# Second edge phase of a graph kernel: score terms summed by TensorE, one exponential more on ScalarE

## What was changed

In the second edge phase, TensorE takes the nine parts of a tile's own and relation terms as nine products of one column each into one column of `psA`, 36 a group in place of 12 of three columns, and VectorE's sum over the parts goes. ScalarE takes a second exponential, of the negative score, and VectorE multiplies with it in place of a reciprocal. In `edge_phase`, VectorE's additions stand in front of and between the score's steps (the first one ahead of them where the score has three steps), and the payload comes ahead of the one-hots of a later group, in both phases. What the first phase does at its end on VectorE comes one step earlier. Before the mixture of experts, half of the slot marks is made by ScalarE, and TensorE takes that half first.

```diff
@@ -1231,20 +1231,23 @@
                     nxt, now, last = (locate(s, dyn, d) for d in (2, 0, -2))
                     if last is not None:
                         tiles = tiles_of(last)
-                    for j, score in enumerate(post["score"]):
-                        if now is not None:
-                            score(dve, v, now, rows, psA, sc, S, fetched)
-                        if last is not None and j < units:
-                            add(last, tiles, j)
+                    for j in range(units):
+                        if j == 0 and last is not None and len(post["score"]) < units:
+                            add(last, tiles, 0)
+                        if now is not None and j < len(post["score"]):
+                            post["score"][j](dve, v, now, rows, psA, sc, S, fetched)
+                        if last is not None:
+                            k = j + units - len(post["score"])
+                            if k < units:
+                                add(last, tiles, k)
+                    if now is not None:
+                        for payload in post["payload"]:
+                            payload(dve, v, now, rows, psA, sc, oh, S)
                     if nxt is not None:
                         onehots(nxt)
-                    if now is not None:
-                        post["payload"][0](dve, v, now, rows, psA, sc, oh, S)
-                    if now is not None and len(post["payload"]) > 1:
-                        post["payload"][1](dve, v, now, rows, psA, sc, oh, S)
+                    if s == GROUPS[l] and post.get("dve_after"):
+                        post["dve_after"](dve)
                 pipeline(dve, 2, 2, step, post.get("dve_besides", ()))
-                if post.get("dve_after"):
-                    post["dve_after"](dve)
 
             @block.scalar
             def _(act):
@@ -1315,13 +1318,20 @@
                             back(pe, S["payload"], g, 2)
                         hold(pe, "pe")
                         for t in range(TPG):
-                            out = psA[:, r % 2, t * 3 * heads:(t + 1) * 3 * heads]
-                            ins = pe.matmul(out, ohT[:, r % 2, t, :], seen[:, :, bass.ds(g * units + t // tpu, 1)]
-                                            .rearrange("p k a -> p (k a)"), start=True, stop=(l == 0))
-                            if l:
-                                pe.matmul(out, ohR[:, r % 2, 0, t, :], relcol[:, 0, :], start=False, stop=False)
-                                ins = pe.matmul(out, ohR[0:R - P, r % 2, 1, t, :], relcol[0:R - P, 1, :], start=False,
-                                                stop=True)
+                            u = g * units + t // tpu
+                            if l == 0:
+                                ins = pe.matmul(psA[:, r % 2, t * terms:(t + 1) * terms], ohT[:, r % 2, t, :],
+                                                seen[:, :, bass.ds(u, 1)].rearrange("p k a -> p (k a)"),
+                                                start=True, stop=True)
+                                continue
+                            out = psA[:, r % 2, t:t + 1]
+                            for k in range(terms):
+                                pe.matmul(out, ohT[:, r % 2, t, :], seen[:, k, bass.ds(u, 1)], start=(k == 0), stop=False)
+                            for k in range(terms):
+                                pe.matmul(out, ohR[:, r % 2, 0, t, :], relcol[:, 0, k:k + 1], start=False, stop=False)
+                            for k in range(terms):
+                                ins = pe.matmul(out, ohR[0:R - P, r % 2, 1, t, :], relcol[0:R - P, 1, k:k + 1],
+                                                start=False, stop=(k == terms - 1))
                         ins.then_inc(S["own_e"], 1)
                     if last is not None:
                         g, q, r = last
@@ -1664,6 +1676,7 @@
                         v.tensor_scalar(slot[:, 1, :], slot[:, 0, :], P - 1, None, ALU.bitwise_and)
                         link(v.tensor_scalar(slot[:, 2, :], slot[:, 0, :], P.bit_length() - 1, None,
                                              ALU.arith_shift_right))
+                        v.tensor_copy(lowf[:, :], slot[:, 1, NT:2 * NT]).then_inc(low_ready, 1)
                         link(v.tensor_copy(slotf[:, :], slot[:, 2, :]))
 
                         by_choice = slotf[:, :].rearrange("p (j t) -> p j t", j=2)
@@ -1674,13 +1687,12 @@
 
                         link(v.tensor_tensor(tile_hot[:, :, 0, :], tile_hot[:, :, 1, :],
                                              iota[:, 1:2 * NT + 1].unsqueeze(2).to_broadcast(tiles), ALU.mult))
-                        link(v.tensor_scalar(tile_hot[:, :, 1, :], tile_hot[:, :, 1, :], unumber[:, 0:1], None, ALU.mult))
-                        for j in range(2):
-                            at = slice(j * NT, (j + 1) * NT)
-                            full = [P, NT, P]
-                            v.tensor_tensor(low_hot[:, at, :], slot[:, 1, at].unsqueeze(2).to_broadcast(full),
-                                            iota[:, 0:P].unsqueeze(1).to_broadcast(full), ALU.is_equal)\
-                                .then_inc(slot_marked, 1)
+                        v.tensor_scalar(tile_hot[:, :, 1, :], tile_hot[:, :, 1, :], unumber[:, 0:1], None, ALU.mult)\
+                            .then_inc(slot_marked, 1)
+                        full = [P, NT, P]
+                        v.tensor_tensor(low_hot[:, 0:NT, :], slot[:, 1, 0:NT].unsqueeze(2).to_broadcast(full),
+                                        iota[:, 0:P].unsqueeze(1).to_broadcast(full), ALU.is_equal)\
+                            .then_inc(slot_marked, 1)
                     srt.vector(dve, link, keys[:, :, :].rearrange("p j t -> p (j t)"), texp[:, :], wheref[:, :],
                                ((0, 2 * NT),), mark_slots)
                     dve.wait_ge(slots_held, 1)
@@ -1716,6 +1728,14 @@
                     ready_table(act, ACT.Exp)
                     act.wait_ge(shifted, 1)
                     nc.scalar.activation(prob[:, :, :], prob[:, :, :], ACT.Exp).then_inc(exped, 1)
+                    act.wait_ge(low_ready, 1)
+                    second = low_hot[:, NT:2 * NT, :]
+                    for t in range(NT):
+                        ins = nc.scalar.activation(second[:, t, :], iota_b[:, 0:P], ACT.Abs, scale=-1.0,
+                                                   bias=lowf[:, t:t + 1])
+                    ins.then_inc(low_spaced, 1)
+                    act.wait_ge(low_spaced, 1)
+                    nc.scalar.activation(second, second, ACT.Relu, scale=-1.0, bias=ones[:, 0:1]).then_inc(low_marked, 1)
 
                 @block.tensor
                 def _(pe):
@@ -1730,12 +1750,15 @@
                     dn.run_pe(pe, gw)
                     srt.tensor(pe)
                     pe.wait_ge(counts_kept, 1)
-                    for c_ in range(2 * NT):
-                        if c_ % NT == 0:
-                            pe.wait_ge(slot_marked, c_ // NT + 1)
+                    for c_ in (*range(NT, 2 * NT), *range(NT)):
+                        if c_ == NT:
+                            pe.wait_ge(slot_marked, 1)
+                            pe.wait_ge(low_marked, 1)
+                        if c_ == 0:
+                            pe.wait_ge(slot_marked, 2)
                         ins = pe.matmul(psE[:, 0, 0:2 * MT], low_hot[:, c_, :],
-                                        tile_hot[:, c_, :, :].rearrange("p k m -> p (k m)"), start=(c_ == 0),
-                                        stop=(c_ == 2 * NT - 1))
+                                        tile_hot[:, c_, :, :].rearrange("p k m -> p (k m)"), start=(c_ == NT),
+                                        stop=(c_ == NT - 1))
                     ins.then_inc(slots_held, 1)
 
             end_phase()
@@ -2149,9 +2172,9 @@
                 end_phase()
 
             inverse = sb("inverse", [P, 2, TPG], c=c)
+            over = sb("one_over_sum", [P, 2, TPG], c=c)
             pipeline, locate, back = ring(GROUPS[1], DEPTH)
-            mine = sb("own_sum1", [P, 2, TPG], c=c)
-            tail, own_summed, leaked = (sem("l1_" + n) for n in ("tail", "own_summed", "leaked"))
+            tail, leaked = (sem("l1_" + n) for n in ("tail", "leaked"))
 
             away = sb("away", [P, TPG, R], BF16, c=c)
             measured = sem("l1_measured")
@@ -2172,25 +2195,19 @@
                 nc.scalar.activation(counts[:, :, T1:T1 + R], away[:, :, :], ACT.Relu, scale=-1.0, bias=ones[:, 0:1])\
                     .then_inc(S["counted"], 1)
 
-            def l1_own(dve, v, at, rows, psA, sc, S, fetched):
-
-                g, q, r = at
-                dve.wait_ge(S["own_e"], g + 1)
-                v.tensor_reduce(mine[:, r % 2, :], psA[:, r % 2, 0:TPG * 3].rearrange("p (t j) -> p t j", t=TPG),
-                                AX.X, ALU.add).then_inc(S["own_used"], 1)
-
```

(19 more changed lines are left out.)

## The computation

```python
score = h[src] @ w_src + h[dst] @ w_dst + rel_e @ w_rel
alpha = jnp.exp(jax.nn.leaky_relu(score))[:, None]
alpha = alpha / jnp.sum(alpha, axis=1, keepdims=True)
msg = (h[src] + rel_e) @ weight_neighbor * alpha
agg = jax.ops.segment_sum(msg, dst, num_segments=n)
```

## The kernel as it stood

| | |
|---|---|
| time, median of 3 runs | 2264.86 us (2260.41 to 2266.36) |
| the profiled execution's own time | 2268.79 us |
| its span | 2267.0 us |
| TensorE busy | 1656.2 us (73%) |
| VectorE busy | 1704.4 us (75%) |
| ScalarE busy | 1065.6 us (47%) |
| GpSimd busy | 1256.8 us (55%) |
| granted TensorE clock, mean | 0.765 |

### Its profile

One profiled execution on the slowest core, in us unless ns is written; L12 is line 12 of the kernel. 1 busy time (PEld: TensorE's weight loads), 2 busy tenths in 40 slices (PEclk: granted clock), 3 DMA queues, 4 the chain that ended last, 5 costly groups with the idle time before them and its releaser, 6 DMA issues. The chain is left out here.

```text
span 2267.0 us, 40456 instructions
## 1 busy us (share of the span) xinstructions
PE 1656.2 (73%) x9301; PEld 1159.6 (51%) x9301; DVE 1704.4 (75%) x4341; ACT 1065.6 (47%) x2858; POOL 1256.8 (55%) x1217
## 2 busy tenths in 40 slices
PE   0577588887777745489999975477777777777188
PEld 0577345444454425489999964233333333334176
DVE  8998777777887757588888727588888888887701
ACT  0275254444444424112222215687878778784231
POOL 0288577777777730126666620477677676660052
PEclk9888766667666665799999997567777677677589
DMA  3012554445444441479999973476666676671332
GB/s 111 2 5 18 133 171 133 132 131 133 133 132 129 128 62 58 162 248 303 305 309 305 299 228 125 148 199 196 190 194 193 194 195 191 194 169 14 102 92 24
DMA packets 212677, 351.09 MB, mean 155 GB/s; under 512 B 45841, under 2 KB 123981, under 8 KB 212589
## 3 DMA queue, kind: packets, MB, share of 16 engines
q0 software_dynamic: 75616, 167.60, 29.6%
q1 hardware_dynamic: 136972, 182.41, 25.6%
HBM read 318.55 MB, written 31.34 MB: 154 GB/s over the span
## 5 line engine op out<-in xcount | busy, mean ns | idle before, releaser
L1164 POOL DMA_INDIRECT e_rows<-table,e_gidx x880 | 842.0, 957 | 311.6 <-issue 268.0
L1227 DVE TENSOR_TENSOR acc<-acc,e_psO 128x260 f32 (+1 forms) x880 | 462.5, 526 | 63.8 <-PE e_psO L1438 17.2
L1438 PE MATMUL e_psO<-e_rows,e_oh 128*128 128x260 f32 x880 | 381.3, 585 | 76.5 <-DVE acc L1227 71.8
L1438 PEld LDWEIGHTS e_psO<-e_rows,e_oh 128*128 128x128 f32 x880 | 220.1, 278 | 179.1 <-DVE acc L1227 131.0
L2266 PE MATMUL e_psO<-e_rows,e_oh 128*128 128x456 bf16 x440 | 217.5, 494 | 106.5 <-DVE acc L1227 105.0
L1319 PEld LDWEIGHTS e_psA<-e_own_of_unit,e_ohT 128*128 128x128 bf16 x880 | 84.2, 101 | 209.7 <-issue 200.2
L1319 PE MATMUL e_psA<-e_own_of_unit,e_ohT 128*128 (+2 forms) x880 | 114.8, 183 | 104.7 <-ACT e_ohT L1271 54.2
L788 POOL DMA_INDIRECT records<-ordered,s_chunk x68 | 119.2, 1752 | 111.0 <-DVE s_chunk L615 80.9
L2166 ACT ACTIVATE away<-iota_b,etype 128x200 bf16<-128x200 bf16 x440 | 165.1, 445 | 0.0
L2268 PE MATMUL e_psO<-e_rows,e_oh 128*128 128x256 bf16 x440 | 159.6, 363 | 0.0
L2267 PE MATMUL e_psO<-e_rows,e_oh 128*128 128x256 bf16 x440 | 159.5, 362 | 0.0
(11 more groups left out here) (441 smaller groups left out, 3736.8 us busy)
## 6 DMA issues: line engine op xcount, KB each, us to landing
hot_run<-in_L_ffn_w_dram SPq DMA_DIRECT2D x107, 512.0 KB, 6.0
XN<-in_L_ffn_w_dram SPq DMA_DIRECT2D x85, 512.0 KB, 5.6
e_edge_row<-edge_rows SPq DMA_DIRECT2D x110, 256.0 KB, 3.6
e_edge_row<-edge_rows SPq DMA_DIRECT2D x110, 128.0 KB, 3.1
e_rows<-table,e_gidx POOLq DMA_INDIRECT x880
table<-frow SPq DMA_DIRECT2D x25, 192.5 KB, 2.3
table<-chunk_steps SPq DMA_DIRECT2D x25, 130.0 KB, 2.0
normed_rows<-Z SPq DMA_DIRECT2D x5, 642.5 KB
```

What stands on the lines that cost most here:

```text
L1164: pool.indirect_dma_start(out=rows[:, r, t, 0:width], out_offset=None, in_=table, in_offset=bass.IndirectOffsetOnAxis(ap=gidx[:, r, t:t + ...
L1227: v.tensor_tensor(d, d, psO[:, units * (r % (4 // units)) + j, 0:accw], ALU.add).then_inc(S["added"], 1)
L1438: return pe.matmul(out[:, 0:A0], oh[:, r, t, :], rows[:, r, t, :], start=start, stop=stop)
```

## Measured

Faster: a run takes 1.7% less time than it did.

The changed kernel takes 2225.48 us (median, 2221.58 to 2227.65) against 2264.43 us before in the same runs: a ratio of 0.9829, 95% interval 0.9818 to 0.9840, 39 us less.

What follows compares the result with a forecast made beforehand. GpSimd's gathers, 5.06 us a group, were the second phase's floor. VectorE's 0.335 us a group (37 us over 110 groups) and some waits, less a quarter, were put at 0.27 us, 30 us: 2236 us, range 2214 to 2264.

Steps and rivals of the forecast that it cites:

- the reciprocal: Second edge phase, VectorE's path: removing the reciprocal saves 0.165 us a group, part of 0.335 us with the sum.
- the sum: Second edge phase, VectorE's path: removing the sum of the own terms saves 0.170 us a group.
- a quarter off: Second edge phase: deduction because TensorE's added and waiting products may hold VectorE up, leaving 0.27 us a group, 30 us.
- waits that it names without a size: Second edge phase: some of VectorE's waits between dependent steps go too; no size given.
- The second exponential: Second edge phase, ScalarE: it should hide behind the last of the four additions, between the score and the weight.
- the added products: Second edge phase, TensorE: 24 more products a group, about 0.94 us, bringing its busy time from 4.03 to 4.97 us.
- The floor: Second edge phase: GpSimd's four gathers and their issue need 5.06 us a group; at most 0.38 us a group to gain.
- The risk: Second edge phase: TensorE's products now wait for the relation one-hots, made after the payload; no size of its own.
- Outside the second phase: First edge phase: new order gives nothing, GpSimd nearly full at 1.31 us a gather; the sort's slot marks count as nil.
- The way to the other side: TensorE's clock, 0.73, falls with one-column products; it needs 5.8 us a group, kernel about 2300 us; slower given 0.13.

## Review

### Why the prediction was right in size and wrong in its parts

The forecast was 2236 us with a range of 2214 to 2264; measured were 2225.48. It put 30 us on the second edge phase, and from its first gather to its last that phase lost 30.4 us. Few of the terms behind this number held, so that they agree is in good part luck: the reciprocal gave more than its term, the sum gave nothing, and the order, which had no term, gave 7 to 9 us. The 30 us do not come out of the forecast's own sum either: a quarter off the 0.335 us of the two instructions that go leaves 0.25 us a group, 28 us; its 0.27 us a group must count in waits that it names without a size.

**The main cause is the reciprocal's move.** With VectorE's reciprocal put back alone, and everything else as changed, the kernel took 2249.50 us, 24 us more than the 2225.48 us of the change (27 us by the ratios to before); the second phase took 583.4 us in place of 563.1. Its term in the forecast was 0.165 us a group, 18 us before the quarter came off. The reciprocal stood between the exponential and the payload, and it cost 0.21 us a group there: its 0.17 us and the wait behind it. Nothing took this time up: VectorE's idle time in front of its additions stayed as it was, 0.53 us a group with the reciprocal and 0.52 without. The second exponential costs nothing in its place, as forecast: ScalarE is through with it while VectorE does the group's last addition. That addition already stood there before the change; what moved away from behind it are the one-hots.

**The step that failed: the sum's move was counted as 0.170 us a group, some 19 of the 37 us of both instructions over 110 groups.** With the sum put back alone (12 products of three columns, VectorE's sum) the kernel took 2225.07 us, against 2225.48 us with the change. The headline of the change gave nothing that can be measured. VectorE's saved time, 0.15 us a group, came back as idle time in front of its additions, 0.52 us a group (50.1 us in 96) where it was 0.37 with the sum (35.3 in 96). The forecast did see the added products and took off a quarter of the whole for them, but they took all that the sum's move had to give. That was less than forecast, too: with 24 of the 36 products left out, so that neither they nor VectorE's sum are there, the kernel took 2218.39 us, some 7 us less than either way of summing, with GpSimd nearly full.

**The floor lies about where the forecast put it, but it does not set the pace.** The forecast took GpSimd's 5.06 us a group as the floor under the phase. With three gathers a group in place of four the kernel took 2223.97 us, no less. GpSimd is full after the change, but VectorE and TensorE, which by the trace wait for each other, set the pace at 5.13 us (563.1 us over 439 gathers, times four). With 24 of the products left out the kernel came to 2218.39 us; there GpSimd makes 96 gathers in 120 us, 1.25 us each, and is close to its own limit. So the gathers' limit lies some 7 us behind.

**The order was not priced.** The forecast named the later one-hots only as a risk. With the second phase put back as it was, but the rest as changed, the kernel took 2255.42 us; with the payload alone set ahead of the one-hots, 2247.35 us: 8 us by these medians, 12 by the ratios to before, 9.0 in the length of the phase. With the changed work, undoing it cost 5 us, 6.7 in the phase. The risk is real and yet outweighed: after the change TensorE waits 60.6 us in 96 groups for the relation one-hots. Why the new order gains all the same was not shown. The additions have no new order of their own in this phase: they follow each other as before, and only the sum in front of them is gone.

**Outside the second phase nothing was expected; 5 us were found.** The kernel with the second phase as before was 0.9979 of the time before (0.9966 to 0.9992), 2 to 8 us less. The traces have most of it in small stretches of serial work: from the split of the slot numbers to the first use of the sorted slots it is 16.90 us where it was 19.07, and the first phase's last sums now run inside a wait. In the other runs with the new slot marks the first of these stretches took 15.6 to 16.9 us. The lines of VectorE after the change at the two ends of the slot marks:

```profile
904.26 0.19 DVE L1675 CAST slot_parts<-where 128x50 int32<-128x50 f32 x1
...
921.16 0.22 DVE L1700 COPY slot_holder<-sort_ps 128x64 f32<-128x64 f32 x1 [1.30 <-PE sort_ps L1759]
```

**The way to the other side did not come.** TensorE's granted clock was to fall with many one-column products and TensorE to need 5.8 us a group. The clock rose, from 0.73 to 0.84 in the stretch from 1640 to 1760 us, and TensorE was busy 4.32 us a group, less than even the 4.97 us that the forecast's sum gave without a change of the clock. The Trainium skill, "TensorE: Matmul & The Clock Gate", section "Part 1: The HAM clock gate", says that "the default state is throttled, and activity releases the throttle"; the trace agrees: with 36 products a group in place of 12 TensorE is busy 101.52 us of 120 in place of 93.98, and the clock is higher, 0.84 against 0.74 in the same stretch of the kernel that had the sum put back alone.

### What to carry to other kernels

A short instruction is worth what its place on the chain is worth: here two VectorE instructions of 0.17 us each were taken away, the reciprocal for 20 to 27 us and the sum for nothing, because the sum was paid for with work on TensorE, for which VectorE then waits. An engine that runs an instruction beside one already there, off the chain, is the better payer, even where it is busy itself: ScalarE, at 102.42 us of 120, hid the second exponential behind an addition of VectorE. And an engine with no idle time left need not be the one that sets the pace: give it less to do and see whether anything moves.

### What the runs showed of the hardware

Products of one column come closely. The 36 of a group stand within 1.00 us, 28 ns each, where they follow the loop products without a gap; the granted clock there is 1.00 (2.4 GHz). They stand within 1.62 us, 45 ns each, behind an idle time of 1.04 us, at a granted clock of 0.50 (1.2 GHz). That idle time is not what lowered the clock: the last tile before it already took 0.42 us for 256 columns (at 1799.07 us), and the tile before that 0.27 us (at 1798.15), with a wait of only 0.18 us between the two. The tiles behind the own products show the same two levels, 0.42 us and 0.27 us for 256 columns. Timeline of TensorE in the changed kernel, start, duration and idle time before:

```profile
1800.74 0.43 PE L1329 MATMUL e_psA<-e_own_of_unit,e_ohT 128*128 x3 [1.04 <-DVE e_relation_hot L1200]
...
1802.36 0.56 PE L2281 MATMUL e_psO<-e_rows,e_oh 128*128 128x456 bf16 x1
...
1802.71 0.42 PE L2282 MATMUL e_psO<-e_rows,e_oh 128*128 128x256 bf16 x1
...
1807.71 0.22 PE L1329 MATMUL e_psA<-e_own_of_unit,e_ohT 128*128 x3
...
1808.71 0.36 PE L2281 MATMUL e_psO<-e_rows,e_oh 128*128 128x456 bf16 x1
...
1808.91 0.27 PE L2282 MATMUL e_psO<-e_rows,e_oh 128*128 128x256 bf16 x1
```

So the 24 added products cost 0.7 to 1.1 us of TensorE a group by these rows (24 times 28 or 45 ns), on either side of the 0.94 us forecast. The higher clock gave part of it back in the products of 256 and 456 columns (from a mean of 492 to 422 ns for the widest, in the stretch from 1500 to 1990 us).
